# Float32 probabilities, values and output projection in a causal attention stage, in place of split float16 pairs

### What is the reference?

```python
scale = 1.0 / sqrt(sqrt(d_head))                      # 16 heads of 16
Q = (X @ Wq.T + bq).reshape(B, S, H, d_head) * scale
K = (X @ Wk.T + bk).reshape(B, S, H, d_head) * scale
V = (X @ Wv.T + bv).reshape(B, S, H, d_head)
scores = einsum('bqhd,bkhd->bhqk', Q, K)              # causal, -inf above the diagonal
attn = softmax(scores)
out = einsum('bhqk,bkhd->bqhd', attn, V).reshape(B, S, D)
return out @ Wo.T + bo
```

### Which lines change?

The values and the probabilities stay float32; one exponential writes the probabilities, and `attend` has one float32 product per block where it had two float16 ones. GpSimd's subtraction goes. The maxima are reduced straight into float32 `peak_rows` (the scaling is done in `augment`), and turned by a float32 transpose. `normalize` reads PSUM without ScalarE's copy. The output projection is one float32 product where it had three float16 ones, and ScalarE and VectorE save one half of the turned rows each. In the projections the float16 splitting of v and of the output weights goes; GpSimd clears the second half of the k stacks at once behind the first.

```diff
-V_COLS = 2 * ATT_DIM + 1
+V_COLS = ATT_DIM + 1
...
-            pool.tensor_copy(A["ident16"][:], consts[:, 0, :]).then_inc(s_const, 1)
             pool.tensor_copy(masks[:], consts[:, 0:3, :]).then_inc(s_const, 1)
-            pool.tensor_copy(w_o_hi[:], w_o[:]).then_inc(s_wo, 1)
-            pool.wait_ge(s_wo, 1)
-            pool.tensor_tensor(w_o_lo[:], w_o[:], w_o_hi[:], ALU.subtract).then_inc(s_wo, 1)
...
             clear_rest(0)
             pool.wait_ge(s_rest, 1)
-            for i in range(TILES):
-                pool.wait_ge(s_v_hi, i + 1)
-                pool.tensor_tensor(v[:, i, :, ATT_DIM:2 * ATT_DIM], v_exact[:, i], v[:, i, :, 0:ATT_DIM],
-                                   ALU.subtract).then_inc(s_v_lo, 1)
             clear_rest(1)
...
-            for i in range(TILES):
-                act.wait_ge(s_v, i + 1)
-                act.activation(v[:, i, :, 0:ATT_DIM], v_exact[:, i], ACT.Copy).then_inc(s_v_hi, 1)
...
+    peak_rows = kit.sb("minus_peak_columns", [P, 2, 2, 2, ROWS])
+    probs = kit.sb("probs", [P, 3, 2, SPAN])
...
             def turn_peaks(n):
-                pe.wait_ge(s_peak, n + 1)
+                pe.wait_ge(s_max, 2 * (n + 1))
...
-                    m = pe.matmul(bank[7][:, P * qt:P * qt + P],
-                                  peak_rows[:, n % 2, qt].rearrange("p j e -> p (j e)"), ident16,
-                                  start=True, stop=True, skip_group_check=True)
+                    m = pe.transpose(bank[7][:, P * qt:P * qt + P],
+                                     peak_rows[:, n % 2, qt].rearrange("p j e -> p (j e)"), ident)
...
-                pe.wait_ge(s_lo, n + 1)
+                pe.wait_ge(s_probs, 2 * (n + 1))
                 if w == 0 and s >= 1:
-                    pe.wait_ge(s_copied, s)
+                    pe.wait_ge(s_norm, s)
...
-                            pe.matmul(out, probs_hi[:, n % 3, jj, block_cols], v_head, start=(kb == 0), stop=False)
-                            m = pe.matmul(out, probs_lo[:, n % 3, jj, block_cols], v_head, start=False,
+                            m = pe.matmul(out, probs[:, n % 3, jj, block_cols], v_head, start=(kb == 0),
                                           stop=(kb == qt))
...
-            for n in range(UNITS):
-                pool.wait_ge(s_hi, 2 * (n + 1))
-                if n >= 3:
-                    pool.wait_ge(s_pv, n - 2)
-                pool.tensor_tensor(probs_lo[:, n % 3], probs[:, n % 2], probs_hi[:, n % 3],
-                                   ALU.subtract).then_inc(s_lo, 1)
-                if n % 3 == 2 and n // 3 < TILES:
-                    pool.tensor_tensor(x[:, n // 3, :], x[:, n // 3, :], loads.bo[:], ALU.add).then_inc(s_bo, 1)
+            for i in range(TILES):
+                pool.tensor_tensor(x[:, i, :], x[:, i, :], loads.bo[:], ALU.add).then_inc(s_bo, 1)
...
-                    act.activation(probs[:, n % 2, jj], banks[:, 4 + jj, 0:SPAN], ACT.Exp)
-                    if n >= 3:
-                        act.wait_ge(s_pv, n - 2)
-                    act.activation(probs_hi[:, n % 3, jj], banks[:, 4 + jj, 0:SPAN], ACT.Exp).then_inc(s_hi, 1)
-            copy_outputs(SETS - 2)
-            copy_outputs(SETS - 1)
+                    if n >= 3:
+                        act.wait_ge(s_pv, n - 2)
+                    act.activation(probs[:, n % 3, jj], banks[:, 4 + jj, 0:SPAN], ACT.Exp).then_inc(s_probs, 1)
...
                 for qt in range(2):
-                    dve.tensor_reduce(peaks[:, n % 2, qt, :],
+                    dve.tensor_reduce(peak_rows[:, n % 2, qt, :, PEAK_ROW:PEAK_ROW + 1].squeeze(2),
                                       banks[:, 2 * (n % 2):2 * (n % 2) + 2, P * qt:P * (2 * qt + 1)],
                                       AX.X, ALU.max, negate=True).then_inc(s_max, 1)
-                dve.wait_ge(s_max, 2 * (n + 1))
-                if n >= 2:
-                    dve.wait_ge(s_turn, n - 1)
-                dve.tensor_scalar(peak_rows[:, n % 2, :, :, PEAK_ROW:PEAK_ROW + 1].squeeze(3), peaks[:, n % 2],
-                                  1.0 / PEAK_SCALE, 0.0, ALU.mult, ALU.add).then_inc(s_peak, 1)
...
-                dve.tensor_tensor(rows, rows, bank[7][:, 0:SEQ].rearrange("p (t n) -> p t n", n=P),
-                                  ALU.add).then_inc(s_aug, 1)
+                dve.scalar_tensor_tensor(rows, bank[7][:, 0:SEQ].rearrange("p (t n) -> p t n", n=P), 1.0 / PEAK_SCALE,
+                                         rows, ALU.mult, ALU.add).then_inc(s_aug, 1)
...
-                dve.wait_ge(s_copied, s + 1)
-                out = sums[:, s % 2]
+                dve.wait_ge(s_pv, SET * (s + 1))
+                out = bank[6][:, 0:4 * SET * V_COLS].rearrange("p (t h d) -> p t h d", t=2, d=V_COLS)
...
-                dve.tensor_tensor(sum_parts[:, s % 2], out[:, :, :, 0:ATT_DIM], out[:, :, :, ATT_DIM:2 * ATT_DIM],
-                                  ALU.add).then_inc(s_part, 1)
...
-                if n >= 6 and n % 2 == 0:
-                    normalize((n - 6) // 2)
-            for s in range(SETS - 3, SETS):
+                if n >= 5 and n % 2 == 1:
+                    normalize((n - 5) // 2)
+            for s in range(SETS - 2, SETS):
...
-                    m = three_products(pe, bank[4 + i % 4][:, 0:DIM], at_hi[:, kt, t], at_lo[:, kt, t],
-                                       w_o_hi[:, kt, :], w_o_lo[:, kt, :], kt == 0, kt == KT - 1)
+                    m = pe.matmul(bank[4 + i % 4][:, 0:DIM], at[:, kt, t], w_o[:, kt, :], start=kt == 0,
+                                  stop=kt == KT - 1)
...
-            for g in range(HALVES * KT):
-                act.wait_ge(s_at, g + 1)
-                act.activation(at_hi[:, g % KT, HALF * (g // KT):HALF * (g // KT) + HALF], turned_bank(g)[:],
-                               ACT.Copy).then_inc(s_at_hi, 1)
+            for h in range(HALVES):
+                act.wait_ge(s_at, KT * h + 1)
+                act.activation(at[:, 0, HALF * h:HALF * h + HALF], turned_bank(KT * h)[:],
+                               ACT.Copy).then_inc(s_at_act, 1)
...
-                dve.tensor_tensor(at_lo[:, g % KT, t], turned_bank(g)[:], at_hi[:, g % KT, t],
-                                  ALU.subtract).then_inc(s_at_lo, 1)
+                dve.tensor_copy(at[:, 1, HALF * h:HALF * h + HALF], turned_bank(KT * h + 1)[:]).then_inc(s_at_dve, 1)
```

More of the change, by code:

```diff
@@ L1877, in attention @@
             "k": kit.sb("k_stacks", [P, ATT_HEADS, TOKENS], F16),
-            "v": kit.sb("v_parts_and_ones", [P, TILES, ATT_HEADS, V_COLS], F16),
-            "w_o_hi": kit.sb("w_o_hi", [P, KT, DIM], F16),
-            "w_o_lo": kit.sb("w_o_lo", [P, KT, DIM], F16),
+            "v": kit.sb("v_and_ones", [P, TILES, ATT_HEADS, V_COLS]),
             "masks": kit.sb("attention_masks", [P, 3, P], BF16),
-            "ident16": kit.sb("attention_identity16", [P, P], F16),
         }
@@ L1891, in attention_projections @@
     x, bank, ident = G["x"], G["bank"], G["ident"]
-    v, w_o_hi, w_o_lo, masks = A["v"], A["w_o_hi"], A["w_o_lo"], A["masks"]
+    v, masks = A["v"], A["masks"]
     select = kit.sb("attention_selections", [P, 4, 4, P], F16)
     raw, biases, stack_bias, bv = loads.raw, loads.biases, loads.stack_bias, loads.bv
-    consts, w_o, s_w, s_small = loads.consts, loads.w_o, loads.s_w, loads.s_small
+    consts, s_w, s_small = loads.consts, loads.s_w, loads.s_small
     w_hi = kit.sb("w_qkv_hi", [P, KT, QKV], F16)
@@ L1900, in attention_projections @@
     root_biases = kit.sb("qk_biases_scaled", [P, 2, KT])
-    v_exact = kit.sb("v_float32", [P, TILES, ATT_HEADS, ATT_DIM])
     exact = kit.sb("qk_float32", [P, 2, HALF])
@@ L1909, in attention_projections @@
     s_const = kit.sem("attention_consts16_done")
-    s_wo = kit.sem("w_o_split")
     s_mm = kit.sem("qkv_projected")
@@ L1916, in attention_projections @@
     s_ones = kit.sem("v_ones_done")
-    s_v_hi = kit.sem("v_hi_done")
-    s_v_lo = kit.sem("v_lo_done")
     s_stacked = kit.sem("stack_selected")
@@ L1955, in clear_rest @@
                 pool.memset(A["k"][r].rearrange("p (g j) t -> p g j t", j=2)[:, :, jj, :], 0.0).then_inc(s_rest, 1)
-            pool.memset(v[:, :, :, 2 * ATT_DIM:V_COLS], 1.0).then_inc(s_ones, 1)
+            pool.memset(v[:, :, :, ATT_DIM:V_COLS], 1.0).then_inc(s_ones, 1)
             pool.memset(select[:], 0.0).then_inc(s_zero, 1)
@@ L1964, in _ @@
             pool.wait_ge(s_const, 4)
-            pool.tensor_copy(A["ident16"][:], consts[:, 0, :]).then_inc(s_const, 1)
             pool.tensor_copy(masks[:], consts[:, 0:3, :]).then_inc(s_const, 1)
-            pool.tensor_copy(w_o_hi[:], w_o[:]).then_inc(s_wo, 1)
-            pool.wait_ge(s_wo, 1)
-            pool.tensor_tensor(w_o_lo[:], w_o[:], w_o_hi[:], ALU.subtract).then_inc(s_wo, 1)
-            pool.wait_ge(s_const, 6)
-            pool.wait_ge(s_wo, 2)
+            pool.wait_ge(s_ones, 1)
+            pool.wait_ge(s_const, 5)
             clear_rest(0)
             pool.wait_ge(s_rest, 1)
```

(96 more changed lines are left out.)

### What does the profiler show before the change?

How to read it: one execution, slowest core, us unless ns; L and a number is a source line. 1 busy time by engine, 2 the same in 40 slices (tenths; PEclk the granted TensorE clock), 3 DMA queues, 4 the chain that set the end, 5 groups by cost and what they waited for, 6 DMA issues and landing times. The chain is left out here.

```text
span 700.3 us, 9662 instructions
## 1 busy us (share of the span) xinstructions
PE 551.7 (79%) x2893; PEld 321.5 (46%) x2893; DVE 443.4 (63%) x974; ACT 278.7 (40%) x614; POOL 328.5 (47%) x291
## 2 busy tenths in 40 slices
PE   2997488888658999993796666676498999999991
PEld 1444135334423444441454655566254566656650
DVE  5894998986433444456587999975843445545541
ACT  3677011110222343331786656740223444444430
POOL 2002956542202333333862766634034677878762
PEclk9999799999979999998898999986558999999996
DMA  7001000000059121130000000005568865545547
GB/s 235 1 0 46 0 0 0 1 0 1 1 132 260 45 57 56 46 109 0 1 0 6 1 1 2 1 1 174 185 209 260 201 135 82 89 79 81 83 63 202
DMA packets 37179, 49.86 MB, mean 71 GB/s; under 512 B 6808, under 2 KB 27432, under 8 KB 37136
## 3 DMA queue, kind: packets, MB, share of 16 engines
q1 hardware_dynamic: 24944, 34.46, 16.3%
q0 software_dynamic: 9024, 12.71, 11.1%
q10 hardware_dynamic: 3168, 2.16, 1.0%
HBM read 38.46 MB, written 10.85 MB: 70 GB/s over the span
## 5 line engine op out<-in xcount | busy, mean ns | idle before, releaser
L1452 POOL DMA_INDIRECT moe_sums_dram<-slot_out,slot_row x47 | 76.4, 1626 | 40.9 <-ACT slot_out L1521 27.1
L1785 PE MATMUL banks<-moe_gate_up,slot_x_turned 128*128 (+1 forms) x188 | 92.2, 613 | 0.0
L979 POOL TENSOR_TENSOR moe_hidden<-moe_activated,moe_scores_spread 128x512 f32<-128x512 f32 x28 | 35.9, 1283 | 95.7 <-DVE moe_activated L1131 64.4
L553 PE MATMUL banks<-scaled_x,g_masked 128*128 128x512 f32 x112 | 59.8, 642 | 16.4 <-DVE banks L663 16.2
L1680 DVE TENSOR_SCALAR slot_gate<-banks 128x256 f32<-128x256 f32 x47 | 20.0, 425 | 81.7 <-PE banks L1785 81.7
L2212 POOL TENSOR_TENSOR probs_lo<-probs,probs_hi 128x768 f16<-128x768 f32 x32 | 52.5, 1642 | 30.8 <-ACT probs_hi L2238 30.8
L1444 POOL DMA_INDIRECT slot_x<-moe_rows_dram,slot_row x47 | 46.9, 998 | 40.1 <-DVE slot_row L1651 26.1
L1113 DVE TENSOR_TENSOR moe_hidden_lo<-moe_hidden,moe_hidden_hi 128x512 f16<-128x512 f32 x28 | 19.4, 693 | 60.6 <-ACT moe_hidden_hi L1005 60.6
L1503 ACT ACTIVATE slot_sigmoid<-slot_gate 128x256 f32<-128x256 f32 x47 | 19.6, 417 | 90.5 <-DVE slot_gate L1680 90.5
L1803 PE MATMUL banks<-moe_down,slot_hidden_turned 128*128 (+1 forms) x188 | 49.1, 384 | 1.4 <-ACT slot_hidden_turned L1509 1.4
L179 PE MATMUL banks<-moe_xt_hi,moe_gate_up_hi 128*128 128x512 f16 x112 | 43.3, 386 | 8.4 <-DVE moe_activated L1131 8.4
(11 more groups left out here) (318 smaller groups left out, 1407.7 us busy)
## 6 DMA issues: line engine op xcount, KB each, us to landing
moe_gate_up<-moe_gate_up_dram SPq DMA_DIRECT2D x16, 512.0 KB, 4.5
moe_down<-moe_down_dram SPq DMA_DIRECT2D x16, 256.0 KB, 2.8
moe_raw_gate_up<-moe_gate_up_dram SPq DMA_DIRECT2D x14, 256.0 KB, 2.8
moe_scores_spread<-moe_scores_dram SPq DMA_DIRECT2D x4, 512.0 KB, 9.6
moe_raw_down<-moe_down_dram SPq DMA_DIRECT2D x14, 128.0 KB, 2.1
w_in_raw<-w_in_dram SPq DMA_DIRECT2D x2, 672.0 KB, 7.4
moe_sums_dram<-zero_rows SPq DMA_DIRECT2D x1, 1152.0 KB, 5.9
residual<-x_dram SPq DMA_DIRECT2D x4, 256.0 KB, 4.4
```

The lines of the kernel that those rows point to most:

```text
L553: pe.matmul(acc(t), weights, scaled_of(n), start=first, stop=(k == 0), skip_group_check=True).then_inc(s_lvl, 1)
L979: pool.tensor_tensor(hid[:, h, :], act_out[:, h, :], row, ALU.mult).then_inc(s_hid, 1)
L1452: pool.indirect_dma_start(sums_dram[j % 2], bass.IndirectOffsetOnAxis(ap=slot_row[:, j:j + 1], axis=0), y[:, j % 4, :], None, compute_op=A ...
L1785: m = pe.matmul(out.rearrange("p (c f) -> p c f", f=P), xgt[:, j % 3, k, :], w_gu[:, bass.ds(4 * e, 4), k, :], start=False, stop=k == KT - 1)
```

### How long did it take before?

| what | us |
|---|---|
| time, median of 3 | 701.31 |
| the profiled execution's own time | 702.5 |
| its span in the trace | 700.3 |
| attention projections, heads, output and norm (from, to) | about 341 to 373, 373 to 464, 465 to 479 |
| 415 to 440: VectorE busy, TensorE busy, GpSimd busy (of 25) | 23.89, 16.62, 16.21 |
| 415 to 440: granted TensorE clock | 0.93 |
| one unit of TensorE's work without a long wait, first `turn_peaks` product to last `attend` product (423.51 to 425.01 and 0.18 for the last) | about 1.5 to 1.7 |
| the 12 `attend` products of that unit (424.73 to 425.01) | 0.3 |
| a 128x128 float32 transpose (L1218: 16 take 2.1) | 0.13 |
| a float32 product with 256 columns (L1785: 188 take 92.2) | 0.49 |
| a float16 product with 256 columns, one to the next, in the output projection (469.50 to 469.61) | 0.11 |
| VectorE sum of the two value parts (L2274): fastest seen, mean | 0.24, 0.58 |
| VectorE normalizing multiply (L2279): fastest seen, mean | 0.29, 0.67 |

### Faster or slower?

The edit cost 1.1% of the run time.

| | before | after |
|---|---|---|
| time, median us (after: 702.96 to 710.47, 4 runs) | 701.29 | 707.63 |
| ratio, with its 95% interval | | 1.011 (1.0068 to 1.0153) |
| span of the profiled execution | 700.3 | 704.1 |
| heads: first scores product to the last normalizing multiply | 373.58 to 464.49: 90.9 | 374.96 to 468.32: 93.4 |
| one unit in the steady loop (20 units, from `augment` to `augment`) | 2.74 | 2.70 |

The kernel became slower by about 1%. The projections take as long as before (33.9 us from 339.69, and 34.1 from 340.90). The profiled execution after had lost 1.2 us ahead of the attention, and its sparse mixture of experts was 2.0 us shorter; neither part is touched by the change. Heads, output projection and norm together lost 4.5 us in it; what makes up the rest of the 6.3 us between the medians is not shown, and the four runs after lie 7.5 us apart.

What follows compares the result with a forecast made beforehand. VectorE was taken to bound the heads at 2.75 us a unit, then TensorE at 2.25: 701.3 - 16 (heads) - 1 (projections) + 1.5 (output projection), about 686 us; 680 to 696 in eight cases of ten.

Steps and rivals of the forecast that it cites:

- the price of `attend`: Heads, TensorE: twelve attend products (0.3 us a unit) become six in float32, 0.11 us each at full clock, so 0.65.
- VectorE was held up by GpSimd: Heads: GpSimd's work on SBUF stretches VectorE's small operations; without its subtraction, scaling and value sum, VectorE needs 1.75 us a unit.
- That the bound would pass to TensorE: Heads: after the change TensorE sets the pace, 2.05 us a unit, 2.25 with waits; 16 us saved over 32 units.
- The two float32 transposes of the row maxima: Heads, turning the maxima on TensorE: two float32 transposes add about 0.2 us a unit.
- The output projection: After the heads: 16 float32 products of 0.49 us against 48 of 0.11; 2.5 us more, partly hidden, so about 1.5.
- The projections of q, k and v: Ahead of the heads: they lose ScalarE's copies of v, perhaps 1 us less.
- The strongest way to end slower: Heads: few-column float32 products cost 0.22 us at any clock; unit 2.9 us, heads 5 us more, kernel about 707; slower 0.04.

### Why was the prediction wrong?

The forecast was 686 us, 680 to 696, faster; measured were 707.63 us against 701.29, a ratio of 1.011 (1.0068 to 1.0153).

**The main cause: a float32 product is two TensorE instructions, and `attend`, the product of the probabilities with the values, became four times as long.** The heads run as 32 units, one per sequence and pair of heads. Twelve float16 products took 0.3 us a unit. The six float32 products that replace them are twelve instructions of 0.104 to 0.111 us at full clock, 1.25 to 1.33 us a unit. TensorE was idle a third of the time before; now it is busy 25.00 of 25 us and sets the pace. With the operands of this one multiplication rounded to float16, and everything else as after, the kernel took 673.02 us, and the heads 61.0 us in place of 93.4.

**The step that failed** was the price of `attend`: six float32 products a unit were put at 0.65 us, at 0.11 each; they took 1.25 to 1.33. The 0.11 was right for one instruction: it came from the router's float32 products with 16 columns, 0.22 us each at half clock. But that row counts 32 instructions, and the code calls 16 products (8 tiles, 2 halves of the channels). Comparing the count with the loop in the code would have shown it. With two instructions a product the forecast's own sum for TensorE's unit is about 2.7 us in place of 2.05: hardly faster than the 2.74 of before.

**VectorE was held up by GpSimd: right.** The forecast took VectorE's pace before the change to come in part from operations that last longer while GpSimd works. In the kernel before, without GpSimd's subtraction and with as many products and exponentials (the float16 probabilities multiplied twice in place of their rests), the scaling of four maxima fell from 0.74 to 0.23 us, the two small operations that normalize the result from 0.58 and 0.67 to 0.24 and 0.29, and the kernel took 675.77 us, ratio 0.9638 (0.9583 to 0.9694). These three fell by 27.7 us over the heads, the heads by 26.4. The Trainium skill says this of the chip in "SBUF — State Buffer", section "Who interferes with whom": VectorE shares one of its two pairs of SBUF ports with GpSimd, and its instructions that use the shared pair (in a two-port mode, or with two inputs in SBUF) contend with GpSimd; for the two-port modes, whoever issues first blocks the other for the whole instruction. The trace agrees: an operation of 0.18 us that began inside GpSimd's subtraction took 1.11 us and ended 0.04 us behind it. With `attend` as six float16 products a unit, without their rests, the change wins 26.4 us (673.02 against 699.40, measured side by side). The float32 multiplication took them back, with a little more.

**That the bound would pass to TensorE: right**, but at 2.70 us a unit, not at 2.25. VectorE was busy 23.89 of 25 us before and 15.01 after.

**The two float32 transposes of the row maxima, put at 0.2 us more a unit:** 0.25 us against 0.11, so 0.14 more. Turned in float16 again, the unit was 2.56 us in place of 2.70.

**The output projection, put at 1.5 us more:** 2.0 more (14.5 to 16.5 us). The price of 0.49 us for a product of 256 columns came near only because two errors cancelled: the row it came from (L1785, 188 instructions for 94 calls) counts each product twice, and its products have 512 columns, not 256. Here each product is two instructions of 0.22 us, 0.43 a product, at clock 1.00 (474.63 to 478.73 us), and each took twice that up to about 474.4 us, where the granted clock was still 0.50. Both together come to 0.51 a product:

```profile
472.31 8.09 PE L2253 MATMUL banks<-w_o,attended_turned 128*128 128x256 f32 x32
```

**The projections of q, k and v, put at 1 us less:** nothing gained, 33.9 us before and 34.1 after.

**A term that was left out: the tail.** From the last addition to q to the end of the heads it is 11.3 us in place of 7.0. Of the last four `attend` two wait for the normalizing of earlier results (1.2 us together), the last three have no other work of TensorE beside them, and the granted clock has fallen to 0.50, so the last 24 instructions take 5.28 us instead of the 2.6 that they take at full clock. Before, the clock fell to 0.50 as well, but there the last twelve float16 products took 0.03 us each. Up to the last addition to q the heads took 82.1 us, in place of 84.0 before.

**The strongest way to end slower** was named with a time of 707 us: that a product with few columns costs 0.22 us at any clock. The price at full clock was nearly that (0.21 to 0.22), but for another reason, the second instruction; and it is not the same at any clock, since in the tail a product takes 0.44 us. That its 707 us are close to the 707.63 measured is luck in part: it had 2.9 us a unit and 5 us more for the heads, where 2.70 and 2.5 were measured, and it left the tail out.

### What carries over to other kernels?

Before you price a product from a row, hold the row's count against the number of calls in the code: here every float32 product counted twice. With 128x128 weights and few columns, splitting into float16 costs TensorE little (0.025 us an instruction against 0.10 for each half of a float32 product), so exchanging two split products for one in float32 pays only where TensorE has room for four times the time of these products. With 256 columns it is less: three float16 products at 0.11 us against 0.43. The cost of splitting lay elsewhere, in GpSimd's subtraction that held up VectorE: without it the old kernel was 23.6 us faster (675.77 against 699.40). Find a cheaper way to that one operation first.

### What did the runs show of the hardware?

A float32 instruction with 17 or 33 columns takes the same time, 0.10 to 0.11 us, about four times a float16 one with the same 128x128 weights (0.025). The Trainium skill, "TensorE: Matmul & The Clock Gate", section "Weight-path perf modes — Fast Weight Load (FWL) and DoubleRow", says that the fast weight load is for types other than float32; it names a theoretical factor of four for fp8 and about two as measured. No run here shows the loading by itself. The weight loads of `attend` (records of PEld, 380 to 450 us) last 0.19 us in float32 and 0.10 in float16, a factor of two; why the instructions differ by four stays open.

In the kernel after, the granted clock fell to 0.50 at about 461 us and stayed there up to 474 us. It fell while the records show TensorE busy all through 459 to 461 us, mostly with these short float32 instructions, and stayed low although it was busy with them all through 464 to 466 us. It was back at 1.00 when the 256-column products of the output projection had run for some 2 us (472.31 to about 474.4). Earlier, in the loop of the same kernel, these instructions alternated with float16 products of 128 and 256 columns, at a clock of 1.00 (415 to 440 us).
